# Row and column scores on the two row halves of the array, one query copy, and a later gather

**Profile.** The page is one execution under the profiler, slowest core; times in us unless marked ns, Lnnn a source line. Parts: engine busy times, 40 slices in busy tenths (PEclk is TensorE's granted clock), DMA queues, the critical chain, the costliest instruction groups (busy, mean ns, idle before and its releaser), DMA issues. The chain is left out here.

```text
span 2540.8 us, 57578 instructions
## 1 busy us (share of the span) xinstructions
PE 2248.3 (88%) x16717; PEld 1540.1 (61%) x16717; DVE 1947.5 (77%) x4482; ACT 1566.2 (62%) x4232; POOL 1181.7 (47%) x2147
## 2 busy tenths in 40 slices
PE   2999999999999999998979669999999999957675
PEld 1777777777777777776646345555555555535454
DVE  6777878778777777775645468888888888669997
ACT  2666666666667666663323258788878887734443
POOL 1444444444444444446611345555655565235665
PEclk9999999999999999998989879999999999988988
DMA  7200000000000000000122100000000000000000
GB/s 222 83 1 0 0 0 0 0 0 0 0 0 0 0 0 0 0 1 30 49 72 73 45 5 8 6 6 4 6 6 6 4 6 5 1 3 15 14 14 21
DMA packets 49546, 44.87 MB, mean 18 GB/s; under 512 B 6528, under 2 KB 40512, under 8 KB 49472
## 3 DMA queue, kind: packets, MB, share of 16 engines
q1 hardware_dynamic: 42256, 29.65, 4.0%
q0 software_dynamic: 6016, 13.64, 1.8%
q10 hardware_dynamic: 1200, 0.67, 0.1%
HBM read 24.02 MB, written 19.92 MB: 17 GB/s over the span
## 5 line engine op out<-in xcount | busy, mean ns | idle before, releaser
L487 POOL TENSOR_TENSOR a_probs<-a_probs,a_rden 128x256 f32<-128x256 f32 (+1 forms) x512 | 413.0, 828 | 617.1 <-DVE a_rden L527 617.1
L449 ACT ACTIVATE a_probs<-a_masked,a_nmax 128x128 f32<-128x128 f32 (+1 forms) x1024 | 451.8, 447 | 4.3 <-DVE a_nmax L521 1.3
L1623 DVE TENSOR_REDUCE q_nmax<-ps 128x2 f32<-128x512 f32 x512 | 346.1, 688 | 66.0 <-PE ps L1232 63.8
L516 DVE TENSOR_TENSOR a_masked<-ps,a_mask 128x768 f32<-128x768 f32 x256 | 245.2, 958 | 144.3 <-PE ps L364 142.8
L435 ACT ACTIVATE a_qkT<-ps 128x512 f32<-128x512 f32 x256 | 151.9, 593 | 310.0 <-PE ps L354 310.0
L1386 ACT ACTIVATE gate_up<-ps 128x512 f32<-128x512 f32 x512 | 297.5, 606 | 52.4 <-PE ps L1257 44.4
L521 DVE TENSOR_REDUCE a_nmax<-a_masked 128x2 f32<-128x256 f32 (+1 forms) x512 | 259.2, 548 | 8.9
L364 PE MATMUL ps<-a_qkT 64*128 64x128 f32 (+1 forms) x2048 | 237.1, 350 | 3.5 <-ACT a_qkT L435 1.4
L1232 PE MATMUL ps<-pool_a 128*128 128x256 bf16 x1024 | 199.7, 278 | 44.4 <-DVE q_nmax L1623 34.9
L374 PE MATMUL ps<-ident,a_probs 128*128 128x128 f32 x1536 | 209.8, 273 | 1.0 <-POOL a_probs L487 0.9
L374 PEld LDWEIGHTS ps<-ident,a_probs 128*128 128x128 f32 x1536 | 183.6, 141 | 27.7 <-POOL a_probs L487 2.3
(11 more groups left out here) (270 smaller groups left out, 4758.6 us busy)
## 6 DMA issues: line engine op xcount, KB each, us to landing
sorted_x<-pool_a SPq DMA_DIRECT2D x5, 1024.0 KB, 9.8
e_x<-sorted_x SPq DMA_DIRECT2D x80, 64.0 KB, 1.7
sorted_y<-e_y POOLq DMA_DIRECT2D x40, 128.0 KB, 2.2
gate_up<-in_gate_up SPq DMA_DIRECT2D x1, 4096.0 KB, 13.9
out<-f_o SPq DMA_DIRECT2D x32, 128.0 KB, 1.8
sorted_x<-b_rows,slot POOLq DMA_INDIRECT x64
sorted_x<-pool_a SPq DMA_DIRECT2D x16, 64.0 KB, 1.5
q_y_rows<-sorted_y,q_at POOLq DMA_INDIRECT x64, 2.5
```

The costliest lines, as they stand in the source:

```text
L449: e = act.activation(probs[:, c % 2, g, part], masked[:, c % 2, g, part], ACT.Exp, bias=nmax[:, c % 2, w, g:g + 1], accum_out=den[:, c % 2 ...
L487: g.tensor_tensor(part, part, spread(rden[:, c % 2, w, :], (w + 1) * P), ALU.mult).then_inc(p_ok, 1)
L516: v.tensor_tensor(masked[:, c % 2], b_s[:, :, 0:COLS], across(row, 2), ALU.add).then_inc(masked_ok, 1)
L1623: v.tensor_reduce(nmax[:, :, h], b_rows[h % 2].rearrange("p (w t) -> p w t", w=WIN), AX.X, ALU.max, negate=True).then_inc(max_ok, 1)
```

**Old kernel.**

| what | value |
|---|---|
| median of three runs | 2541.08 us |
| the profiled execution, and its span | 2542.81 us, 2540.8 us |
| row-score matmuls (L1232), first and last start | 1473.9 and 2209.5 us |
| 1550 to 2150 us: 26 sequences, so one each | 23.1 us |
| 1550 to 1650 us: PE, DVE, ACT, POOL busy | 93.29, 84.28, 80.52, 58.52 us |
| granted clock from 1550 to 2150 us | 1.00 |
| in one head: start of rows (L1232), columns (L1255), pick (L1257) | 1715.77, 1715.99, 1716.21 us |

**Reference program.**

```python
H = 16; Dh = C // H                      # 16 heads of 8
qkv = (x @ qkv_w.T).reshape(B, N, 3, H, Dh)
q, k, v = qkv[:, :, 0], qkv[:, :, 1], qkv[:, :, 2]
q = _rmsnorm(q, q_norm_w)
k = _rmsnorm(k, k_norm_w)
attn = jnp.einsum('bnhd,bmhd->bhnm', q * Dh ** (-0.5), k)
attn = jax.nn.softmax(attn, axis=-1)
out = jnp.einsum('bhnm,bmhd->bnhd', attn, v).reshape(B, N, C)
return out @ proj_w.T + proj_b
```

**Modification.** The query stacks of two heads now share 128 partitions, as the keys do, and one VectorE copy fills them where two filled a half each. Row and column matmuls contract over 64 partitions. In each head's turn, row matmuls of head h and column matmuls of head h ^ 1 alternate, on opposite halves of the partitions; both sets of waits stand ahead of the four. The `pick` matmul contracts over 64 partitions, so the maxima's parts are written twice, and the exponentials go in the order 1, 0, 3, 2 and so on. On GpSimd the gather stands behind `qk_deviation` and `deviation_in`, where it stood ahead of them. The waits on `turned_v` count two copies for each sequence, not four.

```diff
@@ -1125,8 +1125,8 @@
         stack_rows = [k[:].rearrange("p w h s e -> p (w h) s e") for k in stack]
 
         free = m.pool_a[:].rearrange("p t d -> p (t d)").bitcast(BF16)
-        Q_COLS, K_COLS = HEADS * SEQ, PAIRS * SEQ
-        qT = [free[:, p * Q_COLS:(p + 1) * Q_COLS].rearrange("p (j r t) -> p j r t", r=2, t=SEQ) for p in range(2)]
+        Q_COLS, K_COLS = PAIRS * SEQ, PAIRS * SEQ
+        qT = [free[:, p * Q_COLS:(p + 1) * Q_COLS].rearrange("p (j t) -> p j t", t=SEQ) for p in range(2)]
         kT = [free[:, 2 * Q_COLS + p * K_COLS:2 * Q_COLS + (p + 1) * K_COLS].rearrange("p (j t) -> p j t", t=SEQ) for p in range(2)]
         GROUPS, GROUP_ROWS, SLOTS = HEADS // 4, 32, 8
         scratch = m.scratch.rearrange("p t d -> p (t d)")
...
+                        pe.wait_ge(turned_v, times(pe, b, 2) + 1)
                         pe.wait_ge(turned_a, times(pe, b, 2) + 1)
                     for i in range(2):
                         out = b_stack[i].bitcast(BF16).rearrange("p (j w t) -> p j w t", j=4, w=WIN)
@@ -1223,15 +1223,16 @@
                                                  m.ident_b[:])
                         k.then_inc(stack_ps, 1)
 
-                def rows(b, p, b16, h):
+                def rows_may_start(b, b16, h):
                     if h % 8 == 0:
-                        pe.wait_ge(turned_v, times(pe, b, 4) + (2 + h // 4))
+                        pe.wait_ge(turned_v, times(pe, b, 2) + (1 + h // 8))
                         pe.wait_ge(turned_a, times(pe, b, 2) + (1 + h // 8))
                     wait(pe, max_ok, b16 + (h - 1))
-                    for w in range(WIN):
-                        k = pe.matmul(b_rows[h % 2][:, w * SEQ:(w + 1) * SEQ], qT[p][:, h // 2, h % 2, w * P:(w + 1) * P], kT[p][:, h // 2, :],
-                                      start=True, stop=True)
-                    k.then_inc(s_ps, 1)
+
+                def rows(p, h, w):
+                    r = slice(h % 2 * STACK, (h % 2 + 1) * STACK)
+                    return pe.matmul(b_rows[h % 2][:, w * SEQ:(w + 1) * SEQ], qT[p][r, h // 2, w * P:(w + 1) * P], kT[p][r, h // 2, :],
+                                     start=True, stop=True)
 
                 def turn_max(b, half):
                     pe.wait_ge(parts_ok, times(pe, b, 2) + (half + 1))
...
                         k = pe.transpose(b_maxT[:, w * P:(w + 1) * P], max_parts[:, half, w].rearrange("p r h -> p (r h)"), m.ident_b[:])
                     k.then_inc(maxT_ps, 1)
 
-                def columns(b, p, b16, h):
-                    if h % HALF == 0:
-                        pe.wait_ge(maxT_ok, times(pe, b, 2) + (1 + h // HALF))
-                    if h >= 2:
-                        pe.wait_ge(p_ok, b16 + (h - 1))
-                    out = b_cols[h % 2]
-                    for w in range(WIN):
-                        pe.matmul(out[:, w * SEQ:(w + 1) * SEQ], kT[p][:, h // 2, w * P:(w + 1) * P], qT[p][:, h // 2, h % 2, :],
-                                  start=(w == 0), stop=False, skip_group_check=True)
-                    pe.matmul(out.rearrange("p (w t) -> p w t", w=WIN), m.pick[:, h % HALF, :], across(maxT[:, h // HALF, :], WIN),
-                              start=False, stop=True, skip_group_check=True).then_inc(st_ps, 1)
+                def columns_may_start(b, b16, i):
+                    if i % HALF == 0:
+                        pe.wait_ge(maxT_ok, times(pe, b, 2) + (1 + i // HALF))
+                    if i >= 2:
+                        pe.wait_ge(p_ok, b16 + (i - 1))
+
+                def columns(p, h, w):
+                    r = slice(h % 2 * STACK, (h % 2 + 1) * STACK)
+                    pe.matmul(b_cols[h % 2][:, w * SEQ:(w + 1) * SEQ], kT[p][r, h // 2, w * P:(w + 1) * P], qT[p][r, h // 2, :],
+                              start=(w == 0), stop=False, skip_group_check=True)
+
+                def less_max(h):
+                    r = slice(h % 2 * STACK, (h % 2 + 1) * STACK)
+                    pe.matmul(b_cols[h % 2].rearrange("p (w t) -> p w t", w=WIN), m.pick[r, h % HALF, :],
+                              across(maxT[r, h // HALF, :], WIN), start=False, stop=True, skip_group_check=True).then_inc(st_ps, 1)
 
                 def weigh(b, p, g):
                     if g == 0:
@@ -1295,9 +1300,18 @@
                     b16 = times(pe, b, HEADS)
                     for h in range(HEADS):
                         if with_rows:
-                            rows(b + 1, 1 - p, b16 + HEADS, h)
+                            rows_may_start(b + 1, b16 + HEADS, h)
                         if with_columns:
-                            columns(b, p, b16, h)
+                            columns_may_start(b, b16, h)
+                        for w in range(WIN):
+                            if with_rows:
+                                k = rows(1 - p, h, w)
+                            if with_columns:
+                                columns(p, h ^ 1, w)
+                        if with_rows:
+                            k.then_inc(s_ps, 1)
+                        if with_columns:
+                            less_max(h ^ 1)
 
                         if with_out and h == 0:
...
@@ -1383,7 +1397,7 @@
                             act.wait_ge(st_ps, b16 + (h + 1))
                             if h % 4 == 0:
                                 wait(act, sums_ps, times(act, b, GROUPS) + (h // 4 - 1))
-                            act.activation(pT[:, h % SLOTS].rearrange("p w t -> p (w t)"), b_cols[h % 2], ACT.Exp).then_inc(p_ok, 1)
+                            act.activation(pT[:, (h ^ 1) % SLOTS].rearrange("p w t -> p (w t)"), b_cols[(h ^ 1) % 2], ACT.Exp).then_inc(p_ok, 1)
                             if h >= 4 and h % 4 == 1:
                                 keep_sums(b, h // 4 - 1)
                         if with_columns and h == 3:
@@ -1430,7 +1444,7 @@
                         if k % 2 == 0:
                             if k:
                                 g.sem_inc(gate_in, 1)
-                            g.tensor_copy(parts[:, :, k // 2, :], left).then_inc(parts_ok if k == MAX_STEPS else chain_m, 1)
+                            g.tensor_copy(parts[:, :, k // 2::8, :], left.unsqueeze(2).broadcast_to([P, WIN, 2, HALF])).then_inc(parts_ok if k == MAX_STEPS else chain_m, 1)
                         else:
                             g.tensor_tensor(rest[:], left, parts[:, :, k // 2, :], ALU.subtract).then_inc(chain_m, 1)
 
@@ -1503,12 +1517,12 @@
                         split_max(b, 1)
                     if with_x:
                         add_rows(b + 3, 1 - p)
-                        if not isinstance(b, int) or b + 4 < SEQS:
-                            gather(b + 4, p)
                     if with_parts:
                         qk_deviation(b + 2)
                     if with_x:
                         deviation_in(b + 3)
+                        if not isinstance(b, int) or b + 4 < SEQS:
+                            gather(b + 4, p)
                     if with_rows:
                         split_max(b + 1, 0)
                     if with_x:
@@ -1527,8 +1541,6 @@
             @block.vector
             def _(v):
                 for p in range(2):
-                    v.memset(qT[p], 0.0)
-                for p in range(2):
                     v.memset(v1[:, p, :, :, HEAD1:GROUP_ROWS], 0.0).then_inc(set_ok, 1)
                 v.wait_ge(set_ok, 2)
                 for p in range(2):
@@ -1574,12 +1586,11 @@
                     src = normed[1][:].rearrange("p (h e) -> p h e", e=HEAD1)
                     v.tensor_tensor(src, src, stack_rows[1][:, :, part, :], ALU.subtract).then_inc(k_rest_ok, 1)
 
-                def keep_stack(b, p, half, r):
+                def keep_stack(b, p, half):
 
                     v.wait_ge(stack_ps, times(v, b, 4) + (2 * half + 1))
-                    own = slice(r * STACK, (r + 1) * STACK)
-                    v.tensor_copy(qT[p][own, 4 * half:4 * half + 4, r, :],
-                                  b_stack[0].bitcast(BF16)[own, :].rearrange("p (j t) -> p j t", t=SEQ)).then_inc(turned_v, 1)
+                    v.tensor_copy(qT[p][:, 4 * half:4 * half + 4, :],
+                                  b_stack[0].bitcast(BF16).rearrange("p (j t) -> p j t", t=SEQ)).then_inc(turned_v, 1)
 
                 def invert(b, g):
                     v.wait_ge(sumsT_ps, times(v, b, GROUPS) + (g + 1))
@@ -1626,11 +1637,9 @@
                         if with_out and h == 0:
                             invert(b - 1, GROUPS - 1)
                         if with_rows and h == 0:
-                            keep_stack(b + 1, 1 - p, 1, 0)
+                            keep_stack(b + 1, 1 - p, 1)
                         if with_out and h == 0:
                             divide(b - 1, GROUPS - 1)
-                        if with_rows and h == 0:
-                            keep_stack(b + 1, 1 - p, 1, 1)
                         if with_columns and h in (7, 11, 15):
                             invert(b, h // 4 - 1)
```

(7 more changed lines are left out.)

**Effect.** Change in run time: +4.8%.

The changed kernel takes 2663.07 us (median of four runs, 2661.84 to 2664.54) against 2540.64 us before: ratio 1.0482, 95% interval 1.0464 to 1.0501. It is 122.4 us slower.

A forecast was written before the change was run, and what follows sets the result against it. No engine was full; a loop of hand-overs set the second attention's 23.1 us period. +3.1 us delay less 1.1 us of savings gave +2.0 us per sequence, about +59 over some 29 sequences: 2600 us, between 2510 and 2630.

The forecast's parts named there:

- The loop of hand-overs: Second attention: step start to inverse roots 7.4 us, roots to first q remainder 8.8, on to next step 6.9, the whole 23.1.
- The delay of 3.1 us: Gather's 3.3 us between roots and remainder, less 0.15 us of slack, stalls ScalarE about 3.1 us per sequence.
- That GpSimd waited ahead of the roots anyway: GpSimd waits 1.45 us for VectorE before the inverse roots, so the 3.3 us gather ahead of them sits in slack.
- The 1.1 us of savings that were let through to the loop: Estimated part reaching the loop from paired matmuls (up to 3.5 us per sequence) and two dropped VectorE copies (1.4 us).
- The argument on the copies: ScalarE's 1.02 us copy ends later than VectorE's pair (1706.31 against 1706.25) and releases the same matmuls.
- The strongest way to the other side: Faster heads feed the roots earlier, moved gather falls into slack, about 1.2 us per sequence saved: 2506 us; faster 0.25.

**Why the direction was right and the size too small.**

**The cause.** The moved gather alone, on the old matmuls, takes 2663.08 us, as the whole change does (2663.07); with the gather put back the changed kernel takes 2577.96. Behind the inverse roots, the gather's 3.3 us of GpSimd stand in the chain from the roots to the first q remainder, which grows from 8.71 to 11.74 us. ScalarE meets that remainder in program order and idles 2.8 us per sequence; the exponentials behind it, the matmuls that need their banks and the next step all wait. With TensorE's clock kept at 1.00 by useless matmuls in its pauses, the changed kernel takes 2631.71 us, 91 us more than before the change; with the same filling and the gather put back it takes 2543.66. So the longer chain costs some 88 us of the 122 and the low clock 31; the kernel with the gather put back and the pauses filled also loses the 3.5 us that are left.

**The loop of hand-overs** was read rightly: step start to roots, roots to remainder, remainder to next step, with 0.15 us of slack at the remainder. The delay of 3.1 us that was forecast measured 2.9 (3.0 more up to the remainder, 0.13 less behind it).

**That GpSimd waited ahead of the roots anyway** held: without the gather there, that wait grows from 1.3 us (mean of 26 sequences) to 4.0 and the roots start no sooner (7.66 and 7.75 us into the step). A gather at the very end of GpSimd's program cost nothing either (2578.34 against 2577.96 with the gather put back).

**The 1.1 us of savings that were let through to the loop: this term was wrong.** With the gather put back and the clock held at 1.00, pairing the matmuls on the array's halves and dropping two VectorE copies bring nothing: 2543.66 us, ratio 1.0010. The filling matmuls could hide a saving, but without them no part of the loop shrinks either. In that kernel one sequence of 25 kept a clock of 1.00, and its part between ScalarE's copies of the second and third q part took 3.21 us, against 3.22 before the change. The waits say why: the start of the roots is bound by ScalarE's copy and the projection, the stretch to the remainder by GpSimd, the rest by ScalarE's queue. The argument on the copies (ScalarE's ends later than VectorE's) was the right one and should have been carried to its end: the loop had been written down whole, and none of the savings had a place in it.

**The clock was left out.** The forecast took the granted clock of 1.00 as given. In the changed kernel it is 0.80 to 0.83 from 1550 to 2150 us, and that costs 31 us of the 122. It fell in two ways, which two kernels show apart.

- With the gather moved alone, ScalarE's stall makes TensorE pause for 3.03 us in each sequence, and the clock was 0.56 to 0.59 in the 4 us of catching up behind it. The Trainium skill describes this in "TensorE: Matmul & The Clock Gate", section "HAM oscillation — how this bites in real kernels": a long wait in each round of a loop takes the clock down, and the work behind it starts cold every time. There the waits are for a DMA, here they are for ScalarE; the trace agrees in 21 of 22 sequences.
- With the gather put back and the score matmuls still on the array's halves, there is no stall, but less work in the same loop means longer pauses, 1.88 and 0.80 us. The next matmuls run at 0.50 for over 2 us; a weighing took 1.80 us instead of 1.07, ScalarE waited for it, and the kernel lost 36.6 us. Filling the pauses took the time from 2577.96 to 2543.66 us. The joined waits and the new order of exponentials are not the reason: on all 128 rows they cost 3.6 us, at a clock of 1.00. Whether the half height of the matmuls lowers the clock beside the longer pauses, no run tells.

In the changed kernel both come together: the clock falls behind pauses of 1.80 and 0.79 us, and the pause of 2.00 us behind ScalarE's stall follows while it is low.

**The sum.** Forecast +3.1 - 1.1 = +2.0 us per sequence, 2600 us. Measured +2.9 and no saving, +1.1 by the clock, and 0.1 of small rests: +4.1 us on some 30 sequences, 2663 us, which is outside the range of 2510 to 2630. With the delay alone, the forecast would have been 2541 + 29 x 3.1, some 2631 us, about what the changed kernel takes with its clock kept at 1.00.

**Why the two parts don't add up** (36.6 us for the matmuls on halves with the gather put back, 121.7 for the gather moved alone, but 122.4 for both): a low clock costs 31 to 37 us, and only once. With the matmuls on halves alone it is paid between ScalarE's copies of the second and third q part (4.31 us instead of 3.22), where ScalarE waits for a slow weighing. In the changed kernel this stretch takes 3.28 us, and the low clock is paid behind it, up to the next step's start (4.46 us instead of 3.41). With the gather moved alone it is paid there too (4.61 us, but 3.39 in the one sequence whose clock stayed at 1.00). That 2663.08 and 2663.07 us agree to 0.01 us looks like chance, as the clocks of the two kernels differ (0.93 to 0.95 and 0.80 to 0.83).

**The strongest way to the other side**, faster heads feeding the roots so early that the moved gather falls into slack, did not happen: the roots started 0.09 us later into the step, not earlier.

**What to carry to other kernels.**

Write the period of a pipelined loop as a closed sum of stretches between hand-overs, and let a saving count only if it shortens one of them; an operation in a wait costs nothing, and between two links of the chain nearly all of its length (here 3.0 us of 3.3). Where TensorE is not the bound, less work for it can cost: look at the granted clock behind its pauses before making them longer, and test with useless matmuls in the pauses whether the clock is the reason.

**What the runs showed of the hardware.**

- Matmuls of 64 rows on opposite halves of the array do run together: a row and a column matmul of 256 columns start 0.01 us apart, the next pair 0.12 us later, where before the change two matmuls took 0.22 us (1715.77 to 1715.99). The Trainium skill says the same in "TensorEngine Tiling (Array Packing)", section "Key Properties": different tiles work in parallel.
- The clock fell without a long single pause. With the matmuls on halves and the gather put back, the longest pause of TensorE ahead of the fall was 1.88 us, but from 1704 to 1708 us it was busy 2.01 us of 4, and the clock was 0.83 in the second half of that stretch and 0.50 in the 2 us behind it. Before the change the same part of the loop had a clock of 1.00.
- Nor did the same pauses lower it every time: behind pauses of 1.78 and 0.80 us it stayed at 1.00 once in 25 sequences of that kernel, and behind one of 3.02 us once in 22 sequences of the kernel with the gather moved alone.
- 21 useless matmuls of 256 columns per sequence, some 2.3 us of TensorE's time at 0.11 us each, made the kernel 34.3 us faster.
